# Attention and a ternary feed-forward on eight cores: values of two pairs in one bank, row sums and scaling by unit, other first loads, half swaps from ScalarE's queue

**Profile.** How to read it: one execution, slowest core, us unless ns; L and a number is a source line. 1 busy time by engine, 2 the same in 40 slices (tenths; PEclk the granted TensorE clock), 3 DMA queues, 4 the chain that set the end, 5 groups by cost and what they waited for, 6 DMA issues and landing times.

```text
span 3510.0 us, 49496 instructions; the slowest of 8 cores (3447.3 to 3510.0 us)
## 1 busy us (share of the span) xinstructions
PE 3203.2 (91%) x15618; PEld 1519.0 (43%) x15618; DVE 1958.1 (56%) x3493; ACT 1538.0 (44%) x2764; POOL 759.4 (22%) x947
## 2 busy tenths in 40 slices
PE   4999999999888899899899989889988987999998
PEld 1444444434444444444444444444443443444443
DVE  3553435457777777778677777778765134222200
ACT  2431224346667676667666767667761000000000
POOL 0111111112222222222222222222331112221211
PEclk9999999999999999999999999999999998999999
DMA  9999879957676877787777786777778697878653
GB/s 215 266 239 243 278 250 297 311 147 153 133 160 138 134 161 162 134 141 159 150 135 148 158 153 130 148 152 153 141 160 240 240 294 228 269 242 279 221 199 120
DMA packets 832717, 673.92 MB, mean 192 GB/s; under 512 B 684624, under 2 KB 742096, under 8 KB 813392
## 3 DMA queue, kind: packets, MB, share of 16 engines
q1 hardware_dynamic: 783696, 438.47, 53.7%
q0 software_dynamic: 35952, 116.95, 15.2%
q10 hardware_dynamic: 12816, 115.35, 8.9%
HBM read 447.82 MB, written 71.30 MB: 148 GB/s over the span
## 4 chain that ended last, share of the span: by engine, by line
PE 55%; DMA 17%; DVE 10%; issue 8%; ACT 4%; SPq 4%; POOL 2%; DVEq 0%; ACTq 0%; POOLq 0%
PE psum L1313 12%; PE psum L1133 11%; PE psum L1154 7%; PE psum L1219 6%; PE psum L1179 5%; PE psum L1209 5%; PE psum L1275 5%; DMA pt_big<-p_big 4%; DMA ksw<-ke 4%; DMA pt_sml<-p_sml 3%; PE psum L1236 2%; DMA x_c<-xp 2%; SPq L514 2%; DVE negm L836 2%; ACT psum L1063 2%
## 5 line engine op out<-in xcount | busy, mean ns | idle before, releaser
L1219 PE MATMUL psum<-xown,qfc 128*128 128x512 bf16 x2560 | 656.8, 385 | 25.1 <-DVE o_sb L952 19.9
L1179 PE MATMUL psum<-krot,qrot 128*128 128x512 bf16 x2048 | 622.1, 386 | 56.4 <-ACT p_sml L1063 39.7
L836 DVE TENSOR_REDUCE negm<-psum 128x1 f32<-128x1024 f32 x384 | 468.1, 1222 | 281.7 <-PE psum L1179 274.8
L1313 PE MATMUL psum<-qpr,h_c 128*128 128x512 bf16 x2240 | 496.8, 380 | 30.7 <-DVE qpr L924 30.7
L1063 ACT ACTIVATE p_big<-psum,negm 128x1024 bf16<-128x1024 f32 x320 | 356.1, 1114 | 280.3 <-DVE negm L836 200.7
L1063 ACT ACTIVATE psum<-psum,mfin 128x1024 f32<-128x1024 f32 x384 | 416.5, 1085 | 1.2 <-PE psum L1179 0.5
L1219 PEld LDWEIGHTS psum<-xown,qfc 128*128 128x128 bf16 x2560 | 252.9, 99 | 341.3 <-issue 51.3
L1313 PEld LDWEIGHTS psum<-qpr,h_c 128*128 128x128 bf16 x2240 | 218.7, 98 | 299.3 <-issue 36.9
L994 DVE TENSOR_TENSOR out_c<-psum,x_c 128x512 f32<-128x512 f32 x64 | 44.2, 691 | 537.0 <-PE psum L1275 376.7
L1179 PEld LDWEIGHTS psum<-krot,qrot 128*128 128x128 bf16 x2048 | 192.3, 99 | 263.8 <-issue 101.2
L621 POOL TENSOR_TENSOR p_big<-p_big,mk_s 128x256 bf16<-128x256 bf16 x128 | 141.4, 1105 | 673.8 <-DVE p_big L871 673.8
(11 more groups left out here) (106 smaller groups left out, 3690.7 us busy)
## 6 DMA issues: line engine op xcount, KB each, us to landing
h_c<-hT_scr ACTq DMA_DIRECT2D x28, 2560.0 KB, 11.5
fca<-wfc SPq DMA_DIRECT2D x80, 512.0 KB, 6.3
pra<-wpr SPq DMA_DIRECT2D x80, 512.0 KB, 6.9
fcst<-wfc SPq DMA_DIRECT2D x40, 1024.0 KB, 6.1
wst<-wpr SPq DMA_DIRECT2D x80, 512.0 KB, 8.2
x_t<-xp SPq DMA_DIRECT2D x32, 1024.0 KB, 6.5
o_c<-o_scr ACTq DMA_DIRECT2D x32, 1024.0 KB, 15.2
ksw<-ke POOLq DMA_DIRECT2D x192, 128.0 KB, 5.0
```

Of the source, the lines that this page charges most:

```text
L836: v.tensor_reduce(negm[:, j, vv, t:t+1], src, axis=ax, op=ALU.max, negate=True).then_inc(sem["smax"], 1)
L1179: ins = t_.matmul(psum[:, c0+b2*512:c0+(b2+1)*512], qrot[h % 2][:, i*128:(i+1)*128], krot[h % 2][:, :, b*256:(b+1)*256], start=True, stop= ...
L1219: ins = t_.matmul(psum[:, bank:bank+512], qfc[fb % 2][:, cb*128:(cb+1)*128], xown[:, cb, tc*512:(tc+1)*512], start=(cb == 0), stop=(cb == ...
L1313: t_.matmul(psum[:, bank:bank+512], h_c[z % 2][:, fb, c0:c0+128], qpr[q % 2][:, qslot(q, fb), :], start=(fb == 0), stop=False)
```

**Timings so far.**

- median of 3 runs (lowest, highest): 3513.97 us (3501.62, 3525.91)
- the profiled execution: its time, its span on the slowest core: 3511.78 us, 3510.0 us
- spans of the eight cores: 3447.3 to 3510.0 us
- busy: TensorE / VectorE / ScalarE / GpSimd: 91% / 56% / 44% / 22%
- TensorE busy from 1500 to 2000 us; granted clock: 453.86 us of 500; 0.97
- TensorE busy from 200 to 500 us; granted clock: 297.88 us of 300; 0.99
- TensorE busy from 40 to 60 us, from 60 to 80 us: 12.59 us, 16.99 us
- TensorE busy from 2620 to 2700 us: 65.18 us of 80
- VectorE's row maximum of 1,024 columns (L836), one: 1222 ns
- ScalarE's exponential into p_big (L1063), one: 1114 ns

**Reference program.**

```python
xn = layernorm(x)                               # x: 4 x 4096 x 2048
q, k, v = rope(xn @ Wq + bq), rope(xn @ Wk + bk), xn @ Wv + bv   # 16 heads of 128
attn = softmax(q @ k.T / sqrt(128))             # over all keys
attn = attn * tril                              # masked after the softmax
o = (attn @ v) @ Wo + bo
h = square(relu(xn @ ternary(w_fc).T))          # 5120 wide
out = x + o + h @ ternary(w_proj).T
# ternary(w): +-mean|w| where |w| > 0.7 mean|w|, else 0
```

**Change tried.** A values group now holds two pairs (512 columns in one bank, 18 units of 512-column matmuls), stands first in every second window, and is evacuated and counted once. The row sum and reciprocal are taken by unit (128 rows), and scaling goes by tile with two scalars, at slots of their own. The projection and feed-forward groups are dealt out to the windows in another way. Rope comes 8 slots after its projection, not 5; the swap of halves is issued from ScalarE's queue. At the start the second x load waits for the first, and the third and the bias follow the first transpose; the loads of wv wait as well. After the last score window the early down-projection blocks come together, behind all feed-forward groups, and the output bias is loaded earlier in two parts.

```diff
     if h < NH - 1:
-        proj = ((0, 1), (2,), (3,), (4,), (5,), (6,), (7,), ())
-        ffn = (0, 1, 1, 2, 1, 2 if h % 5 == 4 else 1, 1, 2)
+        proj = ((0, 1), (2,), (3, 4), (5,), (6,), (7,), (), ())
+        ffn = (1, 0, 0, 1, 2, 2 if h % 5 == 4 else 1, 3, 1)
         if h == 0:
...
         proj = ((),) * 8
-        ffn = (2, 2, 2, 3, 2, 3, 2, 2)
+        ffn = (3, 2, 3, 2, 3, 1, 3, 1)
     return proj, ffn
...
                 f += 1
-        if wdw >= 2:
-            j = ORDER[(wdw - 2) % 8]
-            groups.append(("A", wdw - 2, 2.0*(j + 1)))
+        if wdw >= 3 and wdw % 2 == 1:
+
+            groups.insert(0 if h < NH else len(groups), ("A", (wdw - 3)//2, 18.0))
         out.append(groups)
...
     return first, second
+
+
+
+
+SUM_AT = (6, 9)
+SCALE_AT = ((8, 8, 9, 9), (11, 11, 12, 12))
+
+
+def scale_slots():
+
+    sums, scales, scaled = {}, {}, {}
+    for u in range(NPAIR):
+        last = ORDER[u % 8] // 2
+        for vv in range(2):
+            sums.setdefault(8*u + SUM_AT[vv], []).append((u, vv))
+            for t in range(last + 1):
+                scales.setdefault(8*u + SCALE_AT[vv][t], []).append((u, vv, t))
+            scaled.setdefault(8*u + SCALE_AT[vv][last], []).append((u, vv))
+    return sums, scales, scaled
...
             sy.dma_start(out=x_t[0][:], in_=d["xp"][0:128, :]).then_inc(sem["x0"], 16)
+            sy.wait_ge(sem["x0"], 16)
             sy.dma_start(out=x_t[1][:], in_=d["xp"][128:256, :]).then_inc(sem["x1"], 16)
-            sy.dma_start(out=x_t[2][:], in_=d["xp"][256:384, :]).then_inc(sem["x2"], 16)
-            sy.dma_start(out=bvq[:], in_=d["bvb"][:, 0:1024]).then_inc(sem["bv"], 16)
             for t in range(NTB):
...
                                        in_=xn_t[t % 2][:]).then_inc(sem[f"xt{t % 2}"], 16)
+                if t == 0:
+                    sy.dma_start(out=x_t[2][:], in_=d["xp"][256:384, :]).then_inc(sem["x2"], 16)
+                    sy.dma_start(out=bvq[:], in_=d["bvb"][:, 0:1024]).then_inc(sem["bv"], 16)
                 if t + 3 < NTB:
...
             for s, fbs in tern_second.items():
-                loads.setdefault(s + 1, []).extend(fb + 1 for fb in fbs if fb + 1 < NFB)
+                loads.setdefault(s + 2, []).extend(fb + 1 for fb in fbs if fb + 1 < NFB)
             loads.setdefault(0, []).append(0)
             h_store = at_slot("F", 3)
-            o_store = at_slot("A", 2)
+            o_store = at_slot("A", 3)
+            scaled = scale_slots()[2]
             for slot in range(8*NWIN + 8):
...
                     sy.dma_start(out=fcst[:], in_=d["wfc3"][fb]).then_inc(sem["fc"], 16)
-                if 1 <= wdw <= NPAIR and s in (4, 7):
-                    u = wdw - 1
-                    v = 0 if s == 4 else 1
+                for u, v in scaled.get(slot - 2, ()):
                     j = ORDER[u % 8]
...
                     if u >= 2:
-                        sy.wait_ge(sem["av"], u - 1)
+                        sy.wait_ge(sem["av"], u//2)
                     sy.dma_start_transpose(
...
         def gpsimd_first(g):
+            g.wait_ge(sem["x0"], 16)
             load_wv(g, 0)
-            g.wait_ge(sem["x2"], 16)
+            g.wait_ge(sem["xt0"], 16)
             load_wv(g, 1)
...
             square = at_slot("F", 2)
+            scaled = scale_slots()[2]
             for slot in range(8*NWIN + 8):
...
                     hn, gi = m // 8 + 1, m % 8
-                    if gi % 2 == 1:
-                        rb = m // 2
-                        b = rb % 2
-                        g.wait_ge(sem["pev"], m + 1)
-                        g.dma_start(out=ksw[b][0:64, :],
-                                    in_=ke[b][64:128, :]).then_inc(sem[f"bsw{b}"], 16)
-                        g.dma_start(out=ksw[b][64:128, :],
-                                    in_=ke[b][0:64, :]).then_inc(sem[f"bsw{b}"], 16)
                     if gi == 3 and hn + 1 < NH:
+                        g.wait_ge(sem["pg"], m + 1)
                         g.dma_start(out=wq_t[:], in_=d["wq"][hn + 1]).then_inc(sem["wq_b"], 16)
                     if gi == 7 and hn + 1 < NH:
+                        g.wait_ge(sem["pg"], m + 1)
                         g.dma_start(out=wk_t[0][:], in_=d["wk"][hn + 1]).then_inc(sem["wk_b"], 16)
-                if 1 <= slot // 8 <= NPAIR and slot % 8 in (3, 6):
-                    mask_unit(g, slot // 8 - 1, 0 if slot % 8 == 3 else 1)
+                for u, vv in scaled.get(slot - 1, ()):
+                    mask_unit(g, u, vv)
                 for f in square.get(slot, ()):
...
-        def row_gain(v, u):
+        def row_sum(v, u, vv):
             j = ORDER[u % 8]
-            v.wait_ge(sem["exp"], 8*u + 8)
-            v.wait_ge(sem["fac"], FAC_COUNT[u])
-            for vv in range(2):
-                ins = v.scalar_tensor_tensor(lf[:, vv, :], lsum[:, j, vv, :], HUGE, fac[:, j, vv, :],
-                                             ALU.min, ALU.mult, accum_out=lrow[:, vv, :])
-            ins.then_inc(sem["d_ls"], 1)
-            v.wait_ge(sem["d_ls"], u + 1)
-            v.reciprocal(lrec[:].rearrange("p v o -> p (v o)"),
-                         lrow[:].rearrange("p v o -> p (v o)")).then_inc(sem["d_lr"], 1)
-            v.wait_ge(sem["d_lr"], u + 1)
-            v.tensor_tensor(gain[:, j, :, :], fac[:, j, :, :], lrec[:].broadcast_to([128, 2, 4]),
-                            ALU.mult).then_inc(sem["gain"], 1)
-            v.wait_ge(sem["gain"], u + 1)
-
-        def scale_unit(v, u, vv):
+            v.wait_ge(sem["exp"], 8*u + 4*vv + 4)
+            if j >= 2:
+                v.wait_ge(sem["fac"], FAC_COUNT[u] - 1 + vv)
+            v.scalar_tensor_tensor(lf[:, vv, :], lsum[:, j, vv, :], HUGE, fac[:, j, vv, :],
+                                   ALU.min, ALU.mult,
+                                   accum_out=lrow[:, vv, :]).then_inc(sem["d_ls"], 1)
+            v.wait_ge(sem["d_ls"], 2*u + vv + 1)
+            v.reciprocal(lrec[:, j, vv:vv+1], lrow[:, vv, :]).then_inc(sem["d_lr"], 1)
+
+        def scale_tile(v, u, vv, t):
...
             pu = p_unit(j, vv)
-            for t in range(last):
+            if t == 0:
+                v.wait_ge(sem["d_lr"], 2*u + vv + 1)
+            if t < last:
                 v.tensor_scalar(pu[:, t*1024:(t+1)*1024], pu[:, t*1024:(t+1)*1024],
-                                gain[:, j, vv, t:t+1], None, ALU.mult)
-            d0, d1 = last*1024, (j + 1)*512
-            v.tensor_scalar(pu[:, d0:d1], pu[:, d0:d1], gain[:, j, vv, last:last+1], None,
-                            ALU.mult).then_inc(sem["scaled"], 1)
+                                fac[:, j, vv, t:t+1], lrec[:, j, vv:vv+1], ALU.mult, ALU.mult)
+            else:
+                v.tensor_scalar(pu[:, t*1024:(j+1)*512], pu[:, t*1024:(j+1)*512],
+                                lrec[:, j, vv:vv+1], None, ALU.mult).then_inc(sem["scaled"], 1)
...
             proj = at_slot("P", 1)
-            rope = at_slot("P", 5)
+            rope = at_slot("P", 8)
             o_evac = at_slot("A", 1)
             tern_first, tern_second = tern_slots()
+            sums, scales, _ = scale_slots()
             v.wait_ge(sem["const"], 48)
...
                     if u >= 2:
-                        v.wait_ge(sem[f"ost{u % 2}"], 16*(u//2))
-                    v.tensor_copy(o_sb[u % 2][:], psum[:, bank:bank+256]).then_inc(sem["oev"], 1)
+                        v.wait_ge(sem[f"ost{u % 2}"], 32*(u//2))
+                    v.tensor_copy(o_sb[u % 2][:].rearrange("p i n -> p (i n)"),
+                                  psum[:, bank:bank+512]).then_inc(sem["oev"], 1)
                 if slot in (NTILE + 6, NTILE + 7, NTILE + 11, NTILE + 13):
                     tern_proj(v, (NTILE + 6, NTILE + 7, NTILE + 11, NTILE + 13).index(slot))
-                if 1 <= wdw <= NPAIR:
-                    if s == 1:
-                        row_gain(v, wdw - 1)
-                    if s == 2:
-                        scale_unit(v, wdw - 1, 0)
-                    if s == 5:
-                        scale_unit(v, wdw - 1, 1)
+                for u, vv in sums.get(slot, ()):
+                    row_sum(v, u, vv)
+                for u, vv, t in scales.get(slot, ()):
+                    scale_tile(v, u, vv, t)
                 for m in rope.get(slot, ()):
...
+        def half_swap(s, m):
+
+            b = (m // 2) % 2
+            s.wait_ge(sem["pev"], m + 1)
+            if m >= 4:
+                s.wait_ge(sem["brope"], m//2 - 1)
+            s.dma_start(out=ksw[b][0:64, :], in_=ke[b][64:128, :]).then_inc(sem[f"bsw{b}"], 16)
+            s.dma_start(out=ksw[b][64:128, :], in_=ke[b][0:64, :]).then_inc(sem[f"bsw{b}"], 16)
+
         def scalar_second(s):
             relu = at_slot("F", 1)
+            swap = at_slot("P", 2)
             for slot in range(8*NWIN + 8):
...
                     root_of_mean(s)
+                for m in swap.get(slot, ()):
+                    if m % 2 == 1:
+                        half_swap(s, m)
```

(70 more changed lines are left out.)

**Predicted.** TensorE was taken to set the attention stage's time but run dry waiting on other engines. From 3,514 us, 58 for that stage, 8 at the start and 6 at the end came off: 3,442 us, between 3,385 and 3,505.

**Effect.** Faster: a run takes 2.9% less time than it did.

The changed kernel took 3,400.9 to 3,421.6 us, against 3,501.6 to 3,525.9 us before: ratio 0.9707, 95% interval 0.9635 to 0.9779, about 103 us less.

The account below looks back on a forecast made before the run.

Parts of the forecast that it names:

- Short values groups expose the evacuation of the group before: Attention stage: TensorE alternates two banks, waiting for evacuations; joining pairs takes 30 us off relu waits, 15 off o_sb's.
- VectorE's wait for the half swap reaches TensorE: Attention stage: VectorE's queue stood 10.32 us for a half swap; mostly ending that takes 15 us off p_sml waits.
- Transposes a slot earlier: Attention stage: later values and transposes issued about a slot earlier take 20 of TensorE's 49.0 us of transpose waits.
- Uneven windows: Attention stage: each head's third window, 32 units, loses some 1.5 us to VectorE's work in 15 heads, 22 us back.
- The start gives 8 us: Kernel start: first transpose held its queue 24.60 us behind loads; with two fewer loads ahead, 8 us gained.
- Two more feed-forward groups: Behind the last tile: two more groups ahead of TensorE's 7.16 us wait for h_q hide about 6 us.
- The strongest way to the other side: Attention stage: 120 swap issues on ScalarE delay score banks, adding some 66 us, ending near 3,550; slower by over 1%: 0.08.

**Why the prediction was right, and where it was wrong.**

The kernel became 2.9% faster (ratio 0.9707). The main cause is two parts of the change of nearly equal weight, and they add up. With the new layout of the background groups alone (beside the small changes at the start and the end) the kernel took 0.9858 of the time before, with the earlier row sums and scaling alone (beside the same) 0.9859; the score windows shortened by 49.0 and 44.7 us, and by 94.4 us with everything.

Direction and range were right: 3,442 us, between 3,385 and 3,505, was forecast, and 3,401 to 3,422 us were measured. Step by step:

- **Short values groups expose the evacuation of the group before; joining two pairs takes 30 us off the relu waits and 15 off those for o_sb.** The waits were the right ones and the size was too small: both (41.5 and 19.9 us) went to nothing. But the join alone does not explain both. With only the join undone, and the order of groups kept, 39.5 us of waits for the copy to o_sb came and 0.9 us for the relu, and the score windows grew by 51 us; with the place and the dealing undone as well, 47.1 us for the relu came back and 5.3 for o_sb, and they grew by 44. So the relu waits went with the new place and dealing of the groups, and the join keeps the same time from being lost to o_sb.
- **VectorE's wait for the half swap reaches TensorE; moving swap and rope, with the sums by unit, takes 15 us off the waits for exponentials into p_sml.** For the swap this step failed. VectorE had waited 63.1 us for swaps between 760 and 2,560 us and waited for none after. With the swap back on GpSimd's queue and the rope back at 5 slots, VectorE waited 43.2 us again, and the kernel took 3,402.8 and 3,407.2 us, as with the whole change. The score windows were 11 us shorter by the median core. With the old layout, putting the swap and the rope back made them 5 us longer, and with the late scaling 11 us longer, where the whole kernel came out no slower (ratio 0.9858 beside 0.9882). So its worth is within some 10 us of nothing, with either sign. The chain of waits passed through that DMA. That a queue whose engine is busy 74% of the time makes up for most of its holds elsewhere would explain this; no run shows it by itself. TensorE's waits for p_sml did fall, from 39.7 to 20.6 us, but those for p_big rose from 13.8 to 41.7.
- **Transposes a slot earlier take 20 of 49 us.** The mechanism was right and mis-sized, and it was not the whole of it: the earlier sums and scaling were half of the gain. With them alone, sums moved from slot 9 to 6 and 9 and scaling from 10 and 13 to 8 to 12, the wait for the big transposes fell from 49.0 to 6.1 us. ScalarE, whose exponentials overwrite the buffer that a transpose reads, waited 18.8 us for the big ones instead of 79.0; TensorE's waits for the exponentials did not fall by it (53.5 and 56.4 us). In the changed kernel the late sums and scaling cost in another way: the transposes held nobody longer, but TensorE waited 91.0 us for exponentials into p_big, not 41.7, and ahead of these ScalarE waited longer for VectorE (124.8 beside 94.3 us for the final maximum of a unit). Late here also means bunched, all scaling of a unit in one slot and not over two; which of the two costs was not separated. And with everything changed 39.6 us of waits for the small transposes remain, which were not there before, since the values now open a window.
- **Uneven windows cost 22 us.** The third window of a head, of 32 units, was to lose 1.5 us to VectorE. On average over the cores, TensorE idled 0.6 us in it, and 2.9 us in the third window of the kernel before. It idled 3.0 us in the fourth, most of it for the small transposes. Whether the short window ahead of it brings that about was not run. The windows are also less even than was counted: in every fifth head the sixth has 66 units (52 before).
- **The terms left out the clock.** The forecast took waits at their length. After the wait of 3.95 us at 1,512 us in the kernel before, the granted clock was 0.50, which is 1.2 of 2.4 GHz, for four microseconds; in the next four it was 0.73, and then 1.00 (start:end, span, PE, PEld, DVE, ACT, POOL busy, clock, DMA share, GB/s):

```profile
1516.00:1520.00 4.00, 3.73 (x9) 1.27 (x10) 2.72 (x12) 4.00 (x7) 0.67 (x1) 0.50 0.06 16
1520.00:1524.00 4.00, 4.00 (x15) 1.60 (x14) 1.92 (x2) 0.87 (x3) 0.00 (x0) 0.73 0.98 186
1524.00:1528.00 4.00, 4.00 (x20) 1.78 (x19) 4.00 (x6) 3.80 (x8) 1.90 (x1) 1.00 0.23 44
```

  Nine matmuls ran in the first stretch and twenty in the last. The Trainium skill, TensorE: Matmul & The Clock Gate, "What's actually happening", says that "the default state is throttled, and activity releases the throttle"; these rows agree. Over the score windows the same matmuls took 25 us less after the change on the slowest core, and 16 us less by the medians of the cores, beside 80 us less idle time.
- **The start gives 8 us.** It gave 3. The first transpose's hold fell from 24.60 to 8.66 us, but the second transpose was then held for 18.76 us. The first three holds came to 36.52 us before (24.60, 6.32 and 5.60) and 33.38 after (8.66, 18.76 and 5.96).
- **Two more feed-forward groups hide 6 of the 7.16 us for h_q.** This failed. In its place TensorE waited 8.01 us for VectorE's ternary weights, and the part behind the last score grew from 865.5 to 871.6 us.
- **The strongest way to the other side, swaps on ScalarE adding 66 us,** did not come about. That queue was no gain either: with swap and rope put back the score windows were 11 us shorter.

The errors cancelled in part, and so far the good fit of the total is luck: the score windows gave 94 us where 58 were forecast, and start and end together cost 3 us where a gain of 14 was. What was not run is the swap and rope change alone in the kernel before; that it gives nothing there is inferred from the two halves adding up to the whole.

**What to carry to other kernels.**

Where groups of work alternate between two buffers, the shortest group sets how fast the one before it must be emptied. Joining short groups to the length of the others took that wait away here without making an engine faster; moving them without joining them only changed which evacuation TensorE waited for. Where one step of a chain over several engines and a transfer is ready earlier than its slot, move it: one to three slots here, with the work spread over two, were worth 45 us. A long wait on another engine's queue in the chain of waits is a candidate, not a price; ask whether TensorE's own list of waits names it.

**What the runs showed of the hardware.**

VectorE did more work, and some of it more slowly, and the kernel was still faster: its busy time in the score windows rose from 1,405.9 to 1,465.5 us. Scaling 1,024 columns of p_big with two scalars took 539 ns by the median against 482 with one. The means are further apart, 592 and 487 ns, and much of that is not the second scalar: of the 384 two-scalar instructions of this length 46 took over 700 ns, and all 46 overlapped in time with a multiplication on GpSimd, whose spans are rough. The row sum's small instruction is the clearest case. Its median stayed, 161 ns after 158, but its mean rose from 158 to 281 ns, because 53 of 256 took over 400 ns and up to 1,021. All of the 53 overlapped with a multiplication on GpSimd, and of the 256 before none did. So the slot to which an instruction is moved also decides what it runs beside.

One copy of 512 columns out of PSUM took 687 ns against 415 for 256, so that joining two saves VectorE 143 ns. Less waiting came with less busy time of TensorE at a higher granted clock (80 and 16 us by the medians), but not in proportion: with the layout undone, and with sums and scaling late, TensorE idled 142 and 138 us in the score windows, not 102, and was busy for 1,676 and 1,671 us, as with the whole change (1,673).
